# Two weight loads begun a quarter at a time in an attention and feed-forward kernel

### What does this kernel compute?

```python
def attn(x, Wq, Wk, Wv, Wp):              # x is layernorm(input)
    q, k, v = (x @ Wq), (x @ Wk), (x @ Wv)          # 16 heads of 64
    scores = einsum('bnhk,bmhk->bhnm', q, k) / 8
    out = einsum('bhnm,bmhv->bnhv', softmax(scores), v).reshape(B, N, D)
    return x + out @ Wp
def ffn(x, weight, aux_weight1, aux_weight2, bias):
    h = ((x @ weight) @ aux_weight1) @ aux_weight2
    return tanh(h + bias)
x = x + attn(layernorm(x), Wq, Wk, Wv, Wp)
x = x + ffn(layernorm(x), weight, aux_weight1, aux_weight2, bias)
```

### Which lines change?

Before, the four quarters of the third weight (`w3`, into buffer A) and of the projection's weight (`wp`, into buffer C) were issued one behind the other as soon as the buffer was free. Now each quarter is put into a list, and the step loop takes one from it at step 1 of a chunk, and in the last two pairs at step 3 as well. A quarter also waits for the value products of the step before. The first two big weights are loaded as before, and no size, buffer or product is changed.

```diff
-        def load_big(dst, sems, wn, after):
+        def load_quarter(dst, sems, wn, i, after):
             need(GP, *after)
-            got = []
-            for i in range(4):
-                got.append(sems[i].inc(GP.dma_start(dst[:, 2048 * i:2048 * (i + 1)],
-                                                    big_d[wn][:, 2048 * i:2048 * (i + 1)])))
-            return got
+            return sems[i].inc(GP.dma_start(dst[:, 2048 * i:2048 * (i + 1)], big_d[wn][:, 2048 * i:2048 * (i + 1)]))
+
+        def load_big(dst, sems, wn):
+            return [load_quarter(dst, sems, wn, i, []) for i in range(4)]
+
+        quarters = deque()
...
             if (e, ch) == (NK - 1, 1):
-                fold["w3_in"] = load_big(bufA, d_A, "w3", [fold["w12_mm"]])
+                fold["w3_in"] = []
+                for i in range(4):
+                    quarters.append(lambda t, i=i: fold["w3_in"].append(
+                        load_quarter(bufA, d_A, "w3", i, [fold["w12_mm"], t])))
...
             if (ct, fh) == (NK - 1, 1):
-                fold["wp_in"] = load_big(bufC, d_C, "wp", [fold["w123_mm"]])
+                fold["wp_in"] = []
+                for i in range(4):
+                    quarters.append(lambda t, i=i: fold["wp_in"].append(
+                        load_quarter(bufC, d_C, "wp", i, [fold["w123_mm"], t])))
...
-        A_in = load_big(bufA, d_A, "w1t", [])
-        B_in = load_big(bufB, d_B, "w2", [])
+        A_in = load_big(bufA, d_A, "w1t")
+        B_in = load_big(bufB, d_B, "w2")
...
+            if quarters and step % 2 and (step == 1 or p >= NP - 2):
+                quarters.popleft()(pv_mm[t0 - 1])
             for t in range(t0, t0 + BATCH):
                 emit_exp(t)
```

### What does the profiler show before the change?

The page is one execution under the profiler, slowest core; times in us unless marked ns, Lnnn a source line. Parts: engine busy times, 40 slices in busy tenths (PEclk is TensorE's granted clock), DMA queues, the critical chain, the costliest instruction groups (busy, mean ns, idle before and its releaser), DMA issues.

```text
span 720.2 us, 21977 instructions; the slowest of 8 cores (716.1 to 720.2 us)
## 1 busy us (share of the span) xinstructions
PE 679.9 (94%) x9112; PEld 429.9 (60%) x9112; DVE 264.8 (37%) x612; ACT 600.8 (83%) x603; POOL 125.3 (17%) x163
## 2 busy tenths in 40 slices
PE   2899999999999998999999999999998989999996
PEld 1556765657665765676567656665676555444443
DVE  4843322232233222322332233223321333556563
ACT  3558999999999998999999999999999899354444
POOL 7660000000000010000000000021010121465654
PEclk9999999999999999999999999999999999999999
DMA  8979500111000019110110100040043000335332
GB/s 243 287 107 173 92 2 2 16 16 18 2 16 2 3 18 146 16 17 2 20 27 3 17 1 3 2 169 9 2 60 61 2 2 3 118 120 169 121 117 118
DMA packets 13345, 41.88 MB, mean 58 GB/s; under 512 B 1600, under 2 KB 1728, under 8 KB 13248
## 3 DMA queue, kind: packets, MB, share of 16 engines
q0 software_dynamic: 5904, 15.21, 13.8%
q1 hardware_dynamic: 7056, 25.17, 10.2%
q10 hardware_dynamic: 288, 0.10, 0.1%
HBM read 46.76 MB, written 8.39 MB: 77 GB/s over the span
## 4 chain that ended last, share of the span: by engine, by line
PE 88%; ACT 3%; DVE 3%; issue 3%; DMA 1%; POOL 0%; SPq 0%; DVEq 0%; ACTq 0%; POOLq 0%
PE sc L372 18%; PE pv L400 16%; PE fl L219 14%; PE fl L258 8%; PE sc L523 5%; PE fl L345 4%; PE fl L328 4%; PE sc L466 4%; PE fl L466 3%; PE sc L219 3%; ACT P L384 2%; PE fl L424 2%; DMA aoT<-x 1%; PE pv L523 1%; PE fl L291 1%
## 5 line engine op out<-in xcount | busy, mean ns | idle before, releaser
L384 ACT ACTIVATE P<-sc,cb 128x1024 bf16<-128x1024 f32 x512 | 528.3, 1116 | 30.5 <-PE sc L372 20.5
L400 PEld LDWEIGHTS pv<-v,P 128*128 128x128 bf16 x4096 | 155.0, 97 | 47.3 <-issue 20.0
L400 PE MATMUL pv<-v,P 128*128 128x65 bf16 x4096 | 170.7, 193 | 6.9 <-DVE ao L416 2.6
L372 PE MATMUL sc<-qT,kT 64*128 64x256 bf16 x2048 | 157.7, 272 | 2.5 <-ACT P L384 1.9
L372 PEld LDWEIGHTS sc<-qT,kT 64*128 64x128 bf16 x2048 | 78.5, 94 | 42.2 <-issue 24.3
L534 ACT ACTIVATE S<-S 128x512 f32<-128x512 f32 x32 | 20.1, 629 | 58.1 <-DVE S L530 58.1
L258 PE MATMUL fl<-wv,S 128*128 128x128 bf16 x960 | 63.8, 219 | 1.7 <-DVE g L308 0.4
L258 PEld LDWEIGHTS fl<-wv,S 128*128 128x128 bf16 x960 | 54.1, 98 | 12.1 <-issue 11.6
L219 PE MATMUL fl<-S,wq 128*128 128x512 bf16 x224 | 57.9, 381 | 0.6
L219 PE MATMUL fl<-S,wk 128*128 128x512 bf16 x200 | 51.7, 381 | 1.0 <-DVE aoT L431 0.2
L270 DVE CAST v<-fl 128x512 bf16<-128x512 f32 x29 | 20.1, 691 | 80.1 <-PE fl L258 80.1
(11 more groups left out here) (128 smaller groups left out, 577.1 us busy)
## 6 DMA issues: line engine op xcount, KB each, us to landing
xs<-x SPq DMA_DIRECT2D x22, 512.0 KB, 5.3
out<-S SPq DMA_DIRECT2D x15, 512.0 KB, 2.9
aoT<-x SPq DMA_DIRECT2D x8, 512.0 KB, 10.9
wk<-wqkv POOLq DMA_DIRECT2D x8, 256.0 KB, 9.4
wq<-wqkv POOLq DMA_DIRECT2D x8, 256.0 KB, 4.7
wv<-wqkv POOLq DMA_DIRECT2D x8, 256.0 KB, 5.1
bufA<-w1t POOLq DMA_DIRECT2D x4, 512.0 KB, 12.6
bufB<-w POOLq DMA_DIRECT2D x4, 512.0 KB, 22.8
```

Source lines behind the costliest of these rows:

```text
L372: ins = TE.matmul(sc[s][:, 512 * h + QC * i:512 * h + QC * (i + 1)], kT[p % 2][64 * h:64 * (h + 1), 128 * m:128 * (m + 1)], qT[p % 2][64 * ...
L384: exp_in[t] = s_se.inc(SE.activation(P[t % NPB][:], sc[s][:], AF.Exp, bias=cb[p % 2][:], scale=0.125))
L400: ins = TE.matmul(bank[PV0][:, col:col + 65], P[t % NPB][:, off:off + 128], v[p % 2][:, VW * (2 * m + h):VW * (2 * m + h) + 65], start=(u ...
```

### How long did it take before?

| | before |
|---|---|
| time, median of 3 | 722.56 us |
| the profiled execution, its own time | 721.76 us |
| its span, slowest of 8 cores | 720.2 us (716.1 to 720.2 us) |
| TensorE matmul busy | 679.9 us (94%) |
| ScalarE busy | 600.8 us (83%) |
| VectorE busy | 264.8 us (37%) |
| GpSimd busy | 125.3 us (17%) |
| DMA packets, bytes | 13345, 41.88 MB |

### Faster or slower?

Run time stayed within half a per cent, down by 0.28%.

With the quarters begun one at a time the kernel takes 720.2 us (median of 8 runs, 719.65 to 722.33) against 722.51 us before (median of 7 runs on the same chip). The ratio is 0.9972, with a 95% interval of 0.9962 to 0.9983, so 2.0 us of 722.5 are saved (1.2 to 2.7). The forecast was 721.3 us, in a range of 719.6 to 723.2 us. Some repeats of several of the kernels ran in a slower state of one die and took over 745 us; all medians and ratios here leave them out.

A forecast was written before the change was run, and what follows sets the result against it. The prediction took TensorE and ScalarE together to bound each step where the change acts. From 722.56 us it subtracted 1.3 us, of at most 2.27 us in issue pieces, giving 721.3 us, range 719.6 to 723.2 us.

The forecast's parts named there:

- The ceiling of 2.27 us: Around both weight loads on the chain that ended last: issue pieces of 1.29, 0.61 and 0.37 us, the most to come back.
- The share of it that comes back: Around both loads: some 1.3 us regained, as the third quarter starts about when the next pair's three slices are issued.
- Instructions arrive late behind 2 MB of weight traffic: While the third weight comes in: the prediction's reading of issue pieces of 1.29 and 0.61 us, with DMA engines full.
- shorter bursts: At both weight loads: quarters should leave fewer instructions late, with no byte or matmul removed; some 1.3 us expected back.
- Nothing new waits: At the first reads of both weights, 320.0 and 558.2 us: quarters should be in time, so no new wait.
- The prediction's schedule: Third weight's last quarter begun near 298 us, read at 320.0; projection's weight in by about 552 us, read at 558.2.
- counter-case: Projection's last quarter begins about 546 us, takes 23.6 us; first product waits 12 us, total about 734 us; no separate chance.

### Why was the prediction right?

**The main cause.** A load of 2 MB that began right behind the product that freed its buffer made a block of TensorE's instructions come late, and TensorE stood still with its data ready. Before the change, pieces of "issue" over 0.35 us around the third weight's load came to 0.70 us on the mean core and 1.90 us on the slowest; after it there are none on any core. Take the stretch around the third weight, from the last product of the first two weights to the first product that reads the third. With neither load in the kernel it takes 52.98 us in the mean of the cores; with the changed kernel's quarters 53.05 us; with both loads whole and early, as before, 54.00 us. The 0.70 us of stops are most of these 0.95 us; the rest is spread too thin to be placed. The stretch around the projection's weight gave 0.41 us more (28.56 to 28.15 us). That is 1.36 us of the mean core.

That it is instructions that come late is seen in the packets. The load used to be issued 0.9 to 1.0 us behind the last product of the first two weights, and the next packet of 16 KB on the instruction queue then began 5.8 to 8.0 us behind that product; in the changed kernel it begins 2.8 to 3.4 us behind it, ahead of the first quarter (3.6 to 3.7 us). Three traced kernels have the whole early load: before, and two in which it was put back, in one of them with the slices held back. On 11 of their 24 cores TensorE stops 9.1 to 9.2 us behind the product, and there the packet began 6.9 to 8.0 us behind it. On the 13 others it began 5.8 to 6.2 us behind it, and once 6.9. Each stop over 0.35 us around either load, 28 in all kernels, ends 2.2 to 3.1 us after such a packet begins.

**The ceiling of 2.27 us.** The prediction summed the pieces of 1.29, 0.61 and 0.37 us on the chain of the slowest core and called that the most to be had. The measured gain is 2.0 us, from the ratio of 0.9972, below it; its interval, 1.2 to 2.7 us, reaches past it. Before the change the slowest core had met the worst of the stops, with 55.3 us in the first stretch where the mean core had 54.0. As the time is that of the slowest core, taking away stops that strike cores unequally can give more than the mean of 1.36 us; this is the likely account of the difference, and was not tested apart. That one core's chain in one execution came so near the measured gain is partly luck: the other cores of that execution had 0 to 1.7 us in such pieces.

**The share of it that comes back.** The prediction counted on 1.3 us, because the third quarter would meet the three slices of the next pair and some crowding would stay. This term was mis-sized: 2.0 us came back, though the interval of 1.2 to 2.7 us still holds 1.3. The slices go out right behind the first quarter, at 269.7 us, since what GpSimd waits for before them is done by then; they cost nothing that shows, and no stop over 0.35 us is left. Had the ceiling been used whole, the forecast would have been 720.3 us, beside 720.2 measured. The three slices are not the cause before the change either: with the third weight whole and early but the slices held back to about 292 us, the kernel took 721.45 us and four cores still stopped for 0.46 to 0.74 us at about 274 us.

**The reason for the gain.** "Instructions arrive late behind 2 MB of weight traffic" was right, but "shorter bursts" was only part of why they no longer do. Whole loads of the third weight were timed at four starts. The ratio is that of the kernel's time to the kernel before, the stretch is the one named above, and the cores are those, of eight, with a stop over 0.35 us around that load.

| third weight | starts at about | time | ratio (95% interval) | mean stretch | cores |
|---|---|---|---|---|---|
| whole, slices behind it | 266 us | 721.45 us | 0.9983 (0.9973 to 0.9993) | 53.65 us | 4 |
| whole, slices held back | 266 us | 721.45 us | 0.9988 (0.997 to 1.0005) | 53.59 us | 4 |
| whole | 269 us | 720.44 us | 0.9975 (0.9957 to 0.9993) | 53.23 us | 1 |
| whole | 277 us | 720.42 us | 0.9978 (0.9959 to 0.9996) | 53.09 us | 0 |
| whole | 285 us | 720.19 us | 0.9975 (0.9964 to 0.9986) | 53.26 us | 0 |
| quarters (the change) | 269 to 294 us | 720.20 us | 0.9972 (0.9962 to 0.9983) | 53.05 us | 0 |
| left out (with the projection's) | - | 719.40 us | 0.9962 (0.9945 to 0.9979) | 52.98 us | 0 |

The times alone don't separate these kernels; the stretches and the stops do.

The change does two things, and the prediction named one. It splits the load, and by taking it up at step 1 of a chunk, behind a wait, it also starts it about 3 us later. For the third weight the later start alone brings 0.77 of the 0.95 us (0.42 of 0.60 us, when the whole early load put back alone, 53.65 us, is taken as the start). The packets show what the 3 us are for: where nothing crowds it, the block that TensorE needs next begins to come 2.8 us or little more behind the last product of the first two weights, and a load issued 3.6 us behind that product finds it on its way. The split may do the rest: with the whole load at 269 us one core of eight still stopped, for 1.03 us, as the block after that one was late in its turn (16.7 us behind the product, 11.2 to 13.6 us on the other cores). One core of one execution is little to go by.

For the projection's weight the later start (about 2 us) takes the stretch from 28.56 to 28.30 us and the split from there to 28.15 us. That weight whole and early in the otherwise changed kernel gave 721.64 us, 0.9992 (0.9977 to 1.0008) of the kernel before, with one core stopping for 1.72 and 1.20 us: one profile's 0.37 us understated what that load can cost.

**Nothing new waits.** The prediction's schedule held on the side that mattered. It put the last quarter of the third weight near 298 us (measured 294.5, read from 318.6 on) and that of the projection's weight near 546 us (545.2, read from 556.1 on). The counter-case, a projection's weight that lands 12 us late and a time of 734 us, took a landing of 23.6 us from the rows of that buffer. This was a wrong reading: the 23.6 us are of a load of input rows into the same buffer at 12.2 us, at the start of the kernel. The quarters of the projection's weight took 6.5 to 14.8 us one behind the other before, and take 5.2 to 5.8 us one at a time, and TensorE shows no wait for them. With 14.8 us in its place the counter-case would have had the last quarter in at about 561 us and a wait of some 3 us.

**What stays open.** Blocks that fall due in the middle of a burst were late too: with the whole load at 277 us the block came 20.8 to 23.1 us behind the last product of the first two weights, where the kernel without the loads has it at 18.2 to 20.5 us, and with the load at 285 us the next one came at 32.6 to 33.5 us, against 28.8 to 29.8 us. No stop followed, so these blocks were needed later than they came. Why TensorE has more time in hand there than at the block behind the first two weights' last product was not taken apart. Nor was why the packet begins 5.8 us behind the product on some cores and 8.0 us on others, nor the 0.39 us by which the stretch around the projection's weight is shorter with no load at all.

### What carries over to other kernels?

When a busy engine shows "issue" of about a microsecond in the middle of a group whose inputs are ready, look at the DMA traffic at that moment and at the instruction queue's packets: bulk loads can starve instruction fetch, even where the load itself is needed 50 us later. Issue such a load some microseconds behind the event that frees its buffer, in pieces if there is slack, and try the start time by itself first; here one load whole at a better start gave nearly what four spread pieces gave (ratios of 0.9975 to 0.9978 against 0.9972, within each other's intervals). Read stretches between fixed instructions on all cores, since a stop of 1 us on one core can set the time of all, and one core's profile tells neither how often it strikes nor how hard.

### What did the runs show that was not expected?

- Such stops are left at other bulk loads: between 40 and 100 us, where the first two big weights come in, pieces over 0.35 us still sum to 0.81 us in the mean before and 1.12 us after, and up to 3.6 us on a core of other runs. The 47 of them over 0.5 us, in all ten kernels, end 2.2 to 3.3 us after a 16 KB packet of the instruction queue begins, as the stops around the two weights do. One core of the run with the load at 277 us stopped for 3.14 us at 72.26 us and had a span of 722.6 us, beside 715.9 to 717.5 us of the seven others. A stop of this length on one core is more than the change saves. TensorE's waits on that core, 40 to 100 us (line, releaser: us in total, times, longest):

```profile
PE pv L402 <- issue: 3.1, 1, 3.1
```

- Between 476 and 492 us, where 3 MB of input rows come back, pieces over 0.35 us sum to 0.33 us in the mean before and 0.38 us after. Most of them don't stand in this relation to a packet, and on core 1 before one stands ahead of a VectorE instruction (1.04 us at 481.47 us). Their cause is open.
- A block of instructions was seen some 5 us late with the 16 DMA engines full. The Trainium skill's "DMA: Bandwidth & Descriptors", section on queues, rings and completion order, says that each engine takes turns between queue rows, packet by packet. By that rule alone a block would wait for little more than the packets of one turn; no run here isolates what the other microseconds are.
